# Second expert products of a mixture stage: two row halves with 128 columns instead of four quadrants

## The diff under test

The four quadrant products of a pair of experts (two row halves by two halves of 64 output columns) become two products, one for each row half, with all 128 output columns. The contraction, the moving operand, the banks written, the waits and the copies out of PSUM stay as they are.

```diff
                     for m in range(8):
                         for e in range(2):
                             rows = slice(e * F, (e + 1) * F)
-                            for dh in range(2):
-                                last = pe.matmul(banks[dh * 64:(dh + 1) * 64, 2 + 2 * e + n % 2, m * G:(m + 1) * G],
-                                                 f2[rows, 8 * q + m, h * P + dh * 64:h * P + (dh + 1) * 64],
-                                                 innerT[rows, 8 * q + m, :], start=True, stop=True)
+                            last = pe.matmul(banks[:, 2 + 2 * e + n % 2, m * G:(m + 1) * G], f2[rows, 8 * q + m, h * P:(h + 1) * P],
+                                             innerT[rows, 8 * q + m, :], start=True, stop=True)
                     last.then_inc(interT_made.sem, 1)
```

## The computation

```python
def _L0_ffn_ref(x, controller, f1, f2, bias):
    grouped = x.reshape(x.shape[:-2] + (-1, ne, d))                 # groups of 16 tokens
    logits = jnp.einsum('...btd,des->...btes', grouped, controller) + tie
    perm = (logits == jnp.max(logits, axis=-3, keepdims=True)).astype(x.dtype)
    sel = jnp.einsum('...btd,...btes->...besd', grouped, perm)
    inner = jax.nn.relu(jnp.einsum('...besd,desf->...besf', sel, f1) + bias)
    inter = jnp.einsum('...besf,esfd->...besd', inner, f2)          # the second expert products
    out = jnp.einsum('...besd,...btes->...btd', inter, perm)
    return out.reshape(x.shape)
```

## The kernel as it stood

| | |
|---|---|
| median of 3 runs | 3867.8 us |
| profiled execution, its own time | 3862.88 us |
| span of the profile | 3861.0 us |
| TensorE (PE) busy | 3450.8 us, 89% |
| TensorE weight loads (PEld) busy | 2313.7 us, 60% |
| VectorE (DVE) busy | 2297.9 us, 60% |
| ScalarE (ACT) busy | 1714.4 us, 44% |
| L1220 PE, instructions and busy | 2048, 36.3 us |
| L1220 PE, idle before, put down to issue | 14.9 us |

### One profiled run, no edit

How to read it: one execution, slowest core, us unless ns; L and a number is a source line. 1 busy time by engine, 2 the same in 40 slices (tenths; PEclk the granted TensorE clock), 3 DMA queues, 4 the chain that set the end, 5 groups by cost and what they waited for, 6 DMA issues and landing times.

```text
span 3861.0 us, 98648 instructions
## 1 busy us (share of the span) xinstructions
PE 3450.8 (89%) x37314; PEld 2313.7 (60%) x37314; DVE 2297.9 (60%) x6821; ACT 1714.4 (44%) x4677; POOL 218.5 (6%) x360
## 2 busy tenths in 40 slices
PE   8999999999999999999986777888888888888884
PEld 4665666566666666566654565666666666666663
DVE  2434343434334343434444553888999999989997
ACT  3434343433434343434432334555555555555552
POOL 0000000000000000000000000010000001100000
PEclk9999999999999999999997898999999999999996
DMA  2211000000000000000005111000000000000000
GB/s 79 52 23 25 18 11 18 11 19 10 19 11 18 17 11 18 11 19 10 19 5 129 46 37 49 19 19 22 19 24 19 19 19 20 22 19 19 24 7 8
DMA packets 118877, 92.99 MB, mean 24 GB/s; under 512 B 36176, under 2 KB 117504, under 8 KB 118272
## 3 DMA queue, kind: packets, MB, share of 16 engines
q1 hardware_dynamic: 118784, 91.65, 8.7%
HBM read 70.62 MB, written 12.60 MB: 22 GB/s over the span
## 4 chain that ended last, share of the span: by engine, by line
issue 85%; PE 5%; POOL 4%; DVE 3%; DMA 1%; ACT 1%; POOLq 0%; SPq 0%; DVEq 0%; ACTq 0%
PE banks L1201 1%; PE banks L1276 1%; PE banks L1220 1%; POOL rstd L834 1%; POOL z_barred L876 1%; POOL match_w L868 1%; DMA xb_in<-x_after_a 1%; POOL match_w L866 0%; PE banks L1154 0%; POOL rstd L857 0%; ACT selT L1739 0%; PE banks L1174 0%; POOL rstd L861 0%; PE banks L1268 0%; DMA xb_res<-x_after_a 0%
## 5 line engine op out<-in xcount | busy, mean ns | idle before, releaser
L934 PE MATMUL banks<-cT,wkv 128*128 128x512 f32 x1024 | 509.3, 621 | 5.2 <-ACT kT L1607 0.9
L934 PE MATMUL banks<-wkv,cT 128*128 128x512 f32 x1024 | 480.4, 602 | 16.4 <-ACT v L1607 15.0
L1633 ACT ACTIVATE probs<-banks,neg_max 128x256 f32<-128x256 f32 x512 | 237.4, 470 | 404.1 <-DVE neg_max L2020 404.1
L2027 DVE COPY probsT<-banks 128x512 f32<-128x512 f32 x256 | 177.0, 692 | 295.3 <-PE banks L994 295.3
L1607 ACT ACTIVATE v<-banks 128x512 f32<-128x512 f32 x256 | 152.9, 597 | 447.0 <-PE banks L934 447.0
L1809 ACT ACTIVATE probs<-probs,neg_max 128x256 f32<-128x256 f32 x512 | 253.4, 497 | 161.4 <-DVE neg_max L2333 158.7
L934 PEld LDWEIGHTS banks<-cT,wkv 128*128 128x128 f32 x1024 | 175.1, 190 | 220.8 <-issue 199.1
L934 PEld LDWEIGHTS banks<-wkv,cT 128*128 128x128 f32 x1024 | 181.8, 190 | 186.0 <-issue 156.1
L1268 PE MATMUL banks<-ident,probs 128*128 128x128 f32 x1024 | 176.8, 313 | 95.4 <-ACT probs2T L1780 81.5
L2020 DVE TENSOR_REDUCE neg_max<-banks 128x2 f32<-128x512 f32 x256 | 174.0, 690 | 107.9 <-PE banks L982 107.8
L1268 PEld LDWEIGHTS banks<-ident,probs 128*128 128x128 f32 x1024 | 130.4, 158 | 151.5 <-ACT probs2T L1780 99.9
(11 more groups left out here) (306 smaller groups left out, 6513.9 us busy)
## 6 DMA issues: line engine op xcount, KB each, us to landing
c_in<-in_ctx SPq DMA_DIRECT2D x32, 512.0 KB, 4.0
cc_in<-in_ctx SPq DMA_DIRECT2D x32, 512.0 KB, 3.9
f<-in_L_ffn_f SPq DMA_DIRECT2D x8, 1024.0 KB, 8.8
x_in<-in_x SPq DMA_DIRECT2D x32, 128.0 KB, 2.0
v<-v SPq DMA_DIRECT2D x64, 64.0 KB, 2.0
x_after_a<-x_out SPq DMA_DIRECT2D x32, 128.0 KB, 1.7
xb_in<-x_after_a SPq DMA_DIRECT2D x32, 128.0 KB, 2.1
xb_res<-x_after_a SPq DMA_DIRECT2D x32, 128.0 KB, 2.3
```

What stands on the lines that cost most here:

```text
L934: last = pe.matmul(bank[:, cols], lhs(h), rhs(h), start=h == 0, stop=h == DH - 1)
L1633: last = act.activation(probs[:, i % 2, hh, :], s_ps[:, i % 2, hh, :], ACT.Exp, bias=neg_max[:, n:n + 1], accum_out=row_sum[:, n:n + 1])
L2027: dve.tensor_copy(probsT[:, i % 2].rearrange("p a b c -> p (a b c)"), pT_ps)\
```

## Timing with the edit

New time over old: 1.0024, so close to no change.

The changed kernel takes 3874.9 us (median of 20 runs, 3865.99 to 3882.19) against 3865.59 us before (20 runs, 3859.36 to 3875.61). The ratio is 1.0024, 95% interval 1.0017 to 1.0031: 0.24% slower, by some 9 us. The forecast of 3851 us, range 3837 to 3867, missed both the sign and the range. The span of the profile is 3873.2 us.

A forecast was written before the change was run, and what follows sets the result against it. TensorE alone was taken to bound the mixture stage. Two groups falling from 3.9 to about 2.8 us, over sixteen pairs, give 17 us, 12 to 24 us in all with smaller effects: 3851 us, range 3837 to 3867.

The forecast's parts named there:

- What bounds the place: Mixture stage: TensorE alone sets the time, ScalarE and VectorE only copy behind it; the gain of 12 to 24 us reaches the end.
- The stops come from instruction delivery: Second expert products: stops of 1.1 to 1.7 us behind bursts of some 126, from instructions delivered no faster than some 30 ns each.
- What a wide row half costs: Second expert products: at least 71 ns, up to 28 ns more for the wider load; 36 to 50 ns with two at once.
- the estimate from the transposes: Wider weight load: up to 28 ns more, from full 128x128 transposes at 152 ns each, 107 of them for their 128 columns.
- The size of the gain: Second expert products: two groups fall from 3.9 to about 2.8 us; sixteen such pairs give 17 us, 12 to 24 in all.
- The opposing case: Second expert products: full-width row halves do not overlap, 71 ns an instruction, 4.5 us a pair, 3878 us; no separate chance given.

## Afterwards

### Why the prediction was wrong

A chunk's second products form 8 groups, and a pair below is two groups. An instruction is one of the two that the profile shows for each float32 product: a pair had 128 before and has 64 after.

**What bounds the place: right.** The prediction held that TensorE alone sets the time of the mixture, and what its second products lose or gain does move the end. The four blocks, from the first product to the transposes behind them, took 12.91, 14.36, 14.08 and 13.73 us before, 55.1 in all, and 15.4 us each after, 61.6 in all. Layer 1 started 6.4 us later.

**The stops come from instruction delivery and vanish with half the instructions: right.** Before, TensorE stopped 15.2 us in all at these products, after every burst of some 126 to 133 of them; after, 0.0 us. With quadrants kept and half as many products of twice the moving columns the stops shrank to 0.6 us, too, while the handing over of the banks was as before; that kernel took 3851.5 us against 3867.5. The instruction queue moved 16 KB packets, 71 before and 63 after. In the trace of the kernel before, three of them start at 2160.39, 2164.38 and 2168.30 us and take 0.9 us each, and the bursts of one chunk go on at 2162.81, 2166.74 and 2170.57 us: one packet for one burst, each 1.4 to 1.5 us after it has landed. The Trainium skill, in "Runtime: NRT & Kernel Launch", section "Instruction fetch mechanics", has the instructions refilled in 16 KiB blocks of 256; 128 products with their loads are 256, so the trace agrees with the block, but not with its remark that the cost is mostly hidden: here a block boundary cost up to 1.7 us.

**What a wide row half costs: wrong, and this is the step that failed.** The prediction took 71 ns for a quadrant's instruction from busy time over count, held the load of 128 weight columns in place of 64 for at most 28 ns more, and came to 36 to 50 ns per instruction with two halves at once. Measured is 56 ns, that is 112 ns for each row half. A quadrant was quicker than thought. ScalarE's copies in the kernel before lie 0.94 us apart inside a burst (timeline; the first copy of the chunk and the second):

```profile
2160.41 0.60 ACT L1746 ACTIVATE selT<-banks 128x512 f32<-128x512 f32 x1 [10.71 <-PE banks L1220]
...
2161.35 0.60 ACT L1746 ACTIVATE selT<-banks 128x512 f32<-128x512 f32 x1 [0.34 <-PE banks L1220]
```

That is for 64 instructions, 14.7 ns each, 59 ns for a quadrant. The burst lengths had their lead-in and lead-out in them: 126 instructions of 14.7 ns are 1.85 us, and the bursts lasted 2.1 to 2.3 us. So the period did not rise from 71 to 99 at most; it went from 59 to 112, 53 ns more, as the weight columns doubled from 64 to 128.

**The main cause of the slower kernel** is this: the moving operand has only 64 columns, so the weight load, not the product, sets the pace, and with twice the weight columns a tile has twice the period, while only half as many tiles work side by side. Four quadrants gave four products per 59 ns; two row halves give two per 112 ns, the same output in 1.9 times the time. TensorE's busy time at these products went from 36.3 to 58.0 us, 21.7 us more, against 15.2 us of stops removed: +6.5 us. That the load sets the pace is shown by the period, which does not depend on the moving columns: at 2.4 GHz it is 56 ns per instruction with 32, with 64 and with 128 of them. With 128 moving columns, and so half as many wide products, these take 8.2 us a chunk instead of 14.5. Nor is it a fixed time for each instruction of TensorE: with all products on one row half the same instruction took 111 ns. The loads' own records (shortest, median and longest in ns), the kernel before first, say it too:

```profile
L1220 PEld LDWEIGHTS banks<-xnb,f x2048: 129/135/135, 2091.1 to 2309.1; 64*64 64x64 f32 x187
```

```profile
L1219 PEld LDWEIGHTS banks<-xnb,f x1024: 182/188/188, 2090.8 to 2316.0; 64*128 64x128 f32 x171
```

A load of 128 columns is recorded 53 ns longer than one of 64, which is just what the period of a tile grew by. No run kept the number of tiles and changed the weight columns alone.

The Trainium skill gives this in "TensorE: Matmul & The Clock Gate", section "LDWEIGHTS (loading the stationary operand)": the load time is about the number of weight columns over 1.2, in ns, whatever the number of rows. An estimate by that is 53 ns for 64 columns and 107 ns for 128; the measured periods of 59 and 112 ns agree to 6 ns.

**How the estimate from the transposes misled.** The 28 ns came from full 128x128 transposes: 152 ns each by busy time over count, less 107 for their moving columns, left 45 ns for a load of 128 columns, and so 28 at most for the 64 columns more. That remainder is no load. Those transposes come in runs of four, whose start and end are in the 152 ns; of the 16 in a row behind the second products of the changed kernel (1.94 us for all, some 0.27 for the last) each follows the one before by 111 ns, so nothing is left over: the load runs behind the product before it. Nor do transposes load like products. The page of the kernel before has both, ordinary products first (busy, mean ns of one load):

```profile
L934 PEld LDWEIGHTS banks<-wkv,cT 128*128 128x128 f32 x1024 | 181.8, 190 | 186.0 <-issue 156.1
...
L994 PEld LDWEIGHTS banks<-ident,probs 128*128 128x128 f32 x1024 | 125.0, 141 | 154.8 <-issue 115.0
```

A load of 128 columns is 141 ns for a transpose and 190 ns for a product, where the quadrants' loads were 135 ns. What a load costs is only seen where the moving part is the shorter of the two. The trace of the kernel before has a few such products with 128 weight columns, which the prediction did not use: in L934's runs of four with 16 moving columns the third and the fourth start 111 ns after the one before (median).

**The size of the gain was too large as well.** A pair was put at 3.9 us from one chunk. Over all four chunks busy and idle time are 51.5 us for 16 pairs, 3.2 us a pair; the first pair of each chunk runs without a stop before it, and the first chunk's stops were 0.5 to 1.4 us where the chunk that was read had 1.1 to 1.7. Even at the forecast 2.8 us a pair the gain would have been 7 us, not 17. After, a pair takes 3.58 us.

**The opposing case named in the prediction**, that two full-width row halves do not overlap, had nearly the right time, 3878 us, by luck: its mechanism is wrong. With both experts' products sent to one row half each instruction took 111 ns at 2.4 GHz instead of 56, so two halves do overlap.

**What stays open.** The mixture accounts for 6.4 us of some 9. In the profiled pair layer 1 was longer as well, at a granted clock of 0.92 in both (stretches, before and after):

```profile
2331.34:3861.00 1529.66, 1267.06 (x15488) 927.64 (x15488) 1328.45 (x4589) 819.79 (x2369) 145.33 (x224) 0.92 0.07 19
```

```profile
2337.76:3873.20 1535.44, 1273.34 (x15488) 932.27 (x15488) 1327.52 (x4589) 820.46 (x2369) 145.63 (x224) 0.92 0.07 19
```

TensorE was busy 6.3 us longer there for the same instructions. The two kernels with 128 moving columns, which are the same in this stretch, had 1530.2 (wide row halves) and 1538.8 us (quadrants) for it, so it varies by that much between single runs. Whether the remaining 3 us of the medians are a lasting effect of the change was not tried.

### What to carry to other kernels

Cost a tile of TensorE by the longer of its weight load (weight columns) and its product (moving columns), and divide by how many tiles work at once: in this kernel's float32 products two wide row halves only matched four quadrants when the moving operand had as many columns as the weights (with 128 moving columns 0.89 us a group against 0.87 us, with 64 it was 1.79 against 0.94). Check a cost taken from another product against the load records: 141 ns for a transpose's 128 columns stood beside 190 ns for a product's. Fewer instructions pay where TensorE stops for "issue" after regular numbers of them, and only as much as those stops last; sum them over all chunks, not over the clearest one, and take the pace of a burst from the distance of its copies rather than from its length.

### What the runs showed of the hardware

- In the two kernels whose second products ran 50 us a chunk, TensorE's granted clock was 0.97 to 1.00 in the first 5 us of the first block and 0.50 (1.2 GHz) from 2110 to 2120 us in it. One had a single row half at work, the other 32 moving columns in each 112 ns. The changed kernel, with both halves and 64 moving columns at work, held 1.00 over 14 us of each of its blocks, which last no longer. At the lower clock a group took 6.83 us, and so the two kernels took 86 to 90 us more than expected.
- The turn of the chunk loop cost TensorE 3.4 to 3.5 us of issue each time before, 10.3 us in three turns. With the wide products of 128 moving columns, 832 loads and as many products a turn, no such stop is left, and no packet of instructions was fetched in the two later turns; with 960 of each, as in the changed kernel, it cost 3.4 to 4.2 us a turn. The loop of the former seems to fit where the latter does not; the runs do not show where the limit lies. The Trainium skill, in "Runtime: NRT & Kernel Launch", section "Instruction fetch mechanics", gives TensorE room for 2,048 instructions. Here 1,664 loads and products seem to fit and 1,920 do not, with the waits and other instructions of the loop on top of both, so the runs neither confirm the figure nor speak against it.
